# Queries, keys and rows turned into columns by DMA transposes instead of TensorE transposes

### What does this kernel compute?

```python
x = layernorm(x + causal_attention_of_one_head(x))        # head of 64
for l in range(2):                                        # DIM 1024, 8 heads of 64, WINDOW 512, HID 2730
    h = shift_token(x)                 # second half of the channels from the token before
    q, k, v = split(h @ wqkv[l])
    q, k = rotary_xpos(l2norm(q) * qs, l2norm(k) * ks)
    x = x + local_attention(q, k, v) @ wo[l]              # own window and the one before
    h = layernorm(shift_token(x)) * lg[l] + lb[l]
    a, g = split(h @ w1[l] + b1[l])
    x = x + (a * gelu(g)) @ w2[l] + b2[l]
out = layernorm(x)
```

### Which lines change?

- `QN` holds the normed queries and keys of a whole tile, 2 x 2048 columns a partition instead of 2 x 512, ordered by pairs of heads. Queries and keys of tiles 2 to 15 are turned by two DMA transposes a tile, of 128 x 2048 each, from `QN` to `QT` and `KT`. `t`, which counted as a heavy part in the spreading of parts over slots, becomes `tt`, which does not.
- The bf16 rows of tiles 8 to 15 are turned from `HB` to `HT` by four DMA transposes of 128 x 1024 a tile.
- The normed rows of tiles 2 to 15, which stand in `HT`, are turned to `H2` by four DMA transposes a tile; VectorE then applies gain and bias in place in `H2` instead of on the way out of PSUM.
- All of these are issued in SyncE's queue. Tiles 0 and 1 keep the TensorE transposes, as do the rows of tiles 0 to 7.

```diff
@@ -57,7 +57,7 @@
         return self
 
     transpose = activation = copy = mul = tensor_copy = tensor_tensor = tensor_scalar = matmul
-    scalar_tensor_tensor = tensor_reduce = bn_stats = bn_aggr = memset = dma_start = nop = matmul
+    scalar_tensor_tensor = tensor_reduce = bn_stats = bn_aggr = memset = dma_start = dma_start_transpose = nop = matmul
 
 
 class Queue:
@@ -182,7 +182,7 @@
     + [f"cw2{l}_{p}" for l in range(2) for p in range(2)]
     + [f"w1r{s}" for s in range(4)] + [f"w2r{s}" for s in range(4)] + [f"qkv{s}" for s in range(2)]
     + [f"w2t{s}" for s in range(8)]
-    + [f"hb{s}" for s in range(4)]
+    + [f"hb{s}" for s in range(4)] + [f"qt{s}" for s in range(2)] + [f"ht{s}" for s in range(4)] + ["nt"]
     + [f"{nm}{k}" for nm in ("xl", "xs", "xrl", "xrs") for k in range(4)]
 )
 
@@ -241,7 +241,7 @@
         self.QT = keep("QT", 2048, BF16)
         self.OT = keep("OT", 2048, BF16)
         self.OTG = keep("OTG", 512, BF16)
-        self.QN = keep("QN", 2 * 512, BF16)
+        self.QN = keep("QN", 2 * 2048, BF16)
         self.TB = keep("TB", 4 * 256, F32)
         self.QSK = keep("QSK", 2 * 256, F32)
         self.GR = keep("GR", 2 * 512, F32)
@@ -300,6 +300,21 @@
         return i == 0 or i >= 5
 
     PE1 = ("z", "g", "gq", "gv", "o", "h", "q", "t", "-")
+
+
+
+    @staticmethod
+    def turns_h(j):
+        return j >= NT
+
+    @staticmethod
+    def turns_n(j):
+        return j >= 2
+
+    @staticmethod
+    def turns_q(j):
+        return j >= 2
+
 
     def parts1(self, i):
         g, z, a, o = self.has(i)
@@ -329,7 +344,7 @@
             for n in range(12):
                 out += [("q", n)] + ([("ql", 2)] if n == 4 else [])
                 if 2 <= n < 10:
-                    out += [("t", n - 2)]
+                    out += [("tt" if self.turns_q(i + 2) else "t", n - 2)]
                 k = n // 2 - (1 if late else 0)
                 if late and o and n % 2 == 1 and 0 <= k < 4:
                     out += [("rb", k), ("ol", k)]
@@ -617,7 +632,7 @@
             self.tensor_gv(e, q, i + 3)
         elif part == "o":
             self.tensor_o(e, q, i, k)
-        elif part == "h":
+        elif part == "h" and not self.turns_h(i + 2):
             self.tensor_rows(e, q, i, "h", i + 2, k)
         elif part == "q":
             self.tensor_q(e, q, i + 2, k)
@@ -627,7 +642,7 @@
             self.tensor_scores(e, q, i, k)
             for v in self.values_after(i, k):
                 self.tensor_values(e, q, i, v)
-        elif part == "b":
+        elif part == "b" and not self.turns_n(i + 1):
             self.tensor_b(e, q, i, k)
         elif part == "ge":
             for v in range(self.counts(i)[0] - 2, self.counts(i)[0]):
@@ -642,7 +657,8 @@
         g, z, a, o = self.has(i)
         if a:
             q.wait_ge(S["vev"], (i + 2, 3))
-            q.wait_ge(S["qte"], (i + 2, 7))
+            if not self.turns_q(i + 2):
+                q.wait_ge(S["qte"], (i + 2, 7))
         if o:
             q.wait_ge(S["oad"], (i + 1, 3, 1))
         if g:
@@ -662,7 +678,7 @@
             q.wait_ge(S["on"], (i + 2, 3, 1))
         if g:
             q.wait_ge(S["gon"], i + 3)
-        if o:
+        if o and not self.turns_n(i + 1):
             q.wait_ge(S["nev"], (i + 1, 7))
 
     @staticmethod
@@ -878,6 +895,8 @@
             elif n == 0:
                 q.wait_ge(S["ex"], self.base[-1] - 1)
                 q.wait_ge(S["on"], (0, 3, 1))
+        elif n < 3 and self.turns_h(j):
+            self.free_after_w2(q, j - 3)
         elif n < 2:
             q.wait_ge(S["hev"], (j, 2 + n))
         elif n == 2:
@@ -886,7 +905,10 @@
             q.wait_ge(S["rp"], (j, n - 3, "sin", 1))
         else:
             q.wait_ge(S["vev"], (j, 0))
-        q.wait_ge(S["hev"], (j, k))
+        if self.turns_h(j):
+            q.wait_ge(M[f"ht{k}"], j)
+        else:
+            q.wait_ge(S["hev"], (j, k))
         q.wait_ge(M[f"qkv{use % 2}"], (j, w))
         for dc in range(DC):
             mm = e.matmul(self.bank(4 + n % 3), self.HT[:, dc * 512 + k * 128:dc * 512 + (k + 1) * 128],
@@ -903,8 +925,8 @@
             q.wait_ge(S["hev"], (j, 1))
         q.wait_ge(S["pm"], (j, m))
         for p in range(4):
-            mm = e.transpose(self.bank16(7)[:, p * 128:(p + 1) * 128],
-                             self.QN[:, (m % 2) * 512 + p * 128:(m % 2) * 512 + (p + 1) * 128], self.IDENT[:, :])
+            c = (m // 4) * 2048 + p * 512 + (m % 4) * 128
+            mm = e.transpose(self.bank16(7)[:, p * 128:(p + 1) * 128], self.QN[:, c:c + 128], self.IDENT[:, :])
         mm.then_inc(S["qtr"].sem, S["qtr"].step((j, m)))
 
     def tensor_scores(self, e, q, i, u):
@@ -928,7 +950,11 @@
                               self.QTG[64 * x:64 * x + 64, lo:512], start=True, stop=True)
         else:
             j, p = i + 2, spec[1]
-            q.wait_ge(S["qte"], (j, 7))
+            if self.turns_q(j):
+                q.wait_ge(self.M["qt0"], j)
+                q.wait_ge(self.M["qt1"], j)
+            else:
+                q.wait_ge(S["qte"], (j, 7))
             for kb, lo, hi in spec[3]:
                 k0 = ((j if kb >= 4 else j - 1) % 2) * 2048 + p * 512 + (kb % 4) * 128
                 for x in range(2):
@@ -1160,10 +1186,13 @@
         rn = self.SS[:, (n % 2) * 16 + 8:(n % 2) * 16 + 16]
         q.wait_ge(S["rp"], (j, n, "add"))
         q.wait_ge(S["pw"], (j, n))
-        if n >= 2:
-            q.wait_ge(S["qtr"], (j, n - 2))
-        e.tensor_tensor(self.QN[:, (n % 2) * 512:(n % 2 + 1) * 512].rearrange("p (h d) -> p h d", h=8),
-                        t1.rearrange("p (h d) -> p h d", h=8), rn.unsqueeze(2).broadcast_to([128, 8, 64]),
+        if j > 0 and self.turns_q(j - 1):
+            q.wait_ge(self.M[f"qt{w}"], j - 1)
+        elif j > 0:
+            q.wait_ge(S["qtr"], (j - 1, n))
+        dst = self.QN[:, w * 2048:(w + 1) * 2048].rearrange("p (a c) -> p a c", a=4)[:, :, k * 128:(k + 1) * 128]
+        e.tensor_tensor(dst.rearrange("p a (x d) -> p a x d", x=2), t1.rearrange("p (a x d) -> p a x d", a=4, x=2),
+                        rn.rearrange("p (a x) -> p a x", a=4).unsqueeze(3).broadcast_to([128, 4, 2, 64]),
                         ALU.mult).then_inc(S["pm"].sem, S["pm"].step((j, n)))
 
     def vector_unit(self, e, q, i, u):
@@ -1225,7 +1254,10 @@
     def vector_b(self, e, q, i, k):
         S, j = self.S, i + 1
         l = j // NT
-        q.wait_ge(S["ntr"], (j, k))
+        if self.turns_n(j):
+            q.wait_ge(self.M["nt"], (j, 3))
+        else:
+            q.wait_ge(S["ntr"], (j, k))
         if j > 0:
             q.wait_ge(S["am"], (j - 1, HCH - 2, "a"))
         else:
@@ -1233,8 +1265,9 @@
             q.wait_ge(S["gvm"], 2)
         for d in range(2):
             dc = 2 * k + d
-            e.tensor_scalar(self.H2[:, dc * 512:(dc + 1) * 512], self.bank16(self.bbank(i, k))[:, d * 512:(d + 1) * 512],
-                            self.cp(f"lg{l}_{dc}"), self.cp(f"lb{l}_{dc}"), ALU.mult, ALU.add).then_inc(
+            dst = self.H2[:, dc * 512:(dc + 1) * 512]
+            src = dst if self.turns_n(j) else self.bank16(self.bbank(i, k))[:, d * 512:(d + 1) * 512]
+            e.tensor_scalar(dst, src, self.cp(f"lg{l}_{dc}"), self.cp(f"lb{l}_{dc}"), ALU.mult, ALU.add).then_inc(
                 S["nev"].sem, S["nev"].step((j, dc)))
 
     def vector_add(self, e, q, i, p, k):
@@ -1384,6 +1417,8 @@
         elif i >= 0 and kind == "h" and self.has(i)[0]:
             q.wait_ge(S["gqm"], i + 3)
             q.wait_ge(S["gvm"], i + 3)
+        elif i >= 0 and self.turns_n(i):
+            q.wait_ge(self.M["nt"], (i, 3))
         elif i >= 0:
             q.wait_ge(S["ntr"], (i, 3))
         s = S["gev" if kind == "g" else "hev"]
@@ -1639,7 +1674,10 @@
         u = self.rows[(kind, t, k)]
         if u >= 4:
             kd, td, kk = self.rows[u - 4]
-            q.wait_ge(S["gtr" if kd == "g" else "htr"], (td, kk))
+            if kd == "h" and self.turns_h(td):
+                q.wait_ge(M[f"ht{kk}"], td)
+            else:
+                q.wait_ge(S["gtr" if kd == "g" else "htr"], (td, kk))
         m = M[f"hb{u % 4}"]
         dst = self.HB[:, (u % 4) * 1024:(u % 4 + 1) * 1024]
         if kind == "g":
@@ -1691,6 +1729,9 @@
 
         def load(sem, key, dst, src):
             e.dma_start(out=dst, in_=src).then_inc(M[sem].sem, M[sem].step(key, 16))
+
+        def turn(sem, key, dst, src):
+            e.dma_start_transpose(out=dst, in_=src).then_inc(M[sem].sem, M[sem].step(key, 16))
 
         for k in range(4):
             self.load_z(load, q, FIRST, k)
@@ -1709,6 +1750,7 @@
                 for h in range(HALVES):
                     for part, k in plan[h]:
                         self.sync_part(load, q, i, part, k)
+                        self.turn_part(turn, q, i, part, k)
         for k in range(4):
             self.store_out(load, q, LAST - 1, k)
         for k in range(4):
@@ -1740,6 +1782,32 @@
         elif part == "rl":
             self.load_r(load, q, i + 1, k)
```

(26 more changed lines are left out.)

### What did one profiled run look like?

One profiled execution on the slowest core, in us unless ns is written; L12 is line 12 of the kernel. 1 busy time (PEld: TensorE's weight loads), 2 busy tenths in 40 slices (PEclk: granted clock), 3 DMA queues, 4 the chain that ended last, 5 costly groups with the idle time before them and its releaser, 6 DMA issues.

```text
span 3172.5 us, 45466 instructions; the slowest of 8 cores (3120.9 to 3172.5 us)
## 1 busy us (share of the span) xinstructions
PE 2827.3 (89%) x14752; PEld 1269.1 (40%) x14752; DVE 1516.7 (48%) x2737; ACT 1124.1 (35%) x1543; POOL 503.5 (16%) x605
## 2 busy tenths in 40 slices
PE   3665799989989899899998989999999999999998
PEld 1222343434434344343433434443434444444343
DVE  3544435534465353644534445454646464545332
ACT  3434334353443534434322332424333333333110
POOL 2222211110111101111111111111212111201000
PEclk7777899999999999999999999999999999999999
DMA  8789975858568585577878775667675756665863
GB/s 179 135 164 152 218 193 173 247 144 238 171 178 259 134 237 169 161 211 195 222 194 215 190 213 174 189 212 204 207 220 184 213 174 210 185 204 154 259 193 118
DMA packets 213066, 609.89 MB, mean 192 GB/s; under 512 B 24267, under 2 KB 47391, under 8 KB 205798
## 3 DMA queue, kind: packets, MB, share of 16 engines
q10 hardware_dynamic: 103296, 269.24, 30.1%
q1 hardware_dynamic: 86326, 281.46, 27.1%
q0 software_dynamic: 23216, 56.29, 12.5%
HBM read 579.25 MB, written 123.84 MB: 222 GB/s over the span
## 4 chain that ended last, share of the span: by engine, by line
PE 72%; DMA 12%; DVE 6%; issue 4%; ACT 3%; POOL 1%; ACTq 0%; SPq 0%; DVEq 0%; POOLq 0%
PE ps L696 34%; PE ps L719 14%; PE ps L892 10%; DMA sb_W2R<-scr_w 4%; PE ps L965 4%; DMA sb_W1R<-scr_w 3%; PE ps L865 3%; PE ps L935 2%; ACT sb_PX L1465 2%; DMA sb_TB<-ROPE 1%; PE ps L807 1%; DMA dx<-sb_XL 1%; DVE sb_ST L1078 1%; DVE sb_XR L1247 1%; PE ps L953 1%
## 5 line engine op out<-in xcount | busy, mean ns | idle before, releaser
L696 PE MATMUL ps<-sb_H,sb_W1R 128*128 128x512 bf16 x5504 | 1277.0, 382 | 59.0 <-DMA sb_W1R<-scr_w 37.5
L696 PEld LDWEIGHTS ps<-sb_H,sb_W1R 128*128 128x128 bf16 x5504 | 535.5, 99 | 676.8 <-issue 90.1
L719 PE MATMUL ps<-sb_W2R,sb_U 128*128 128x512 bf16 (+1 forms) x2728 | 694.9, 391 | 63.0 <-DMA sb_W2R<-scr_w 33.1
L1355 ACT ACTIVATE sb_GR<-ps,sb_CP 128x512 f32<-128x512 f32 x352 | 242.3, 688 | 822.8 <-PE ps L696 731.6
L1465 ACT ACTIVATE sb_PX<-ps 128x1024 bf16<-128x1024 f32 (+1 forms) x372 | 367.0, 990 | 470.0 <-PE ps L935 414.6
L1071 DVE SCALAR_TENSOR_TENSOR sb_U<-ps,sb_CP,sb_GR 128x512 bf16<-128x512 f32 x352 | 259.3, 747 | 476.5 <-PE ps L696 476.3
L719 PEld LDWEIGHTS ps<-sb_W2R,sb_U 128*128 128x128 bf16 (+1 forms) x2728 | 255.5, 99 | 376.0 <-issue 139.8
L892 PE MATMUL ps<-sb_QKV,sb_HT 128*128 128x512 bf16 x1536 | 375.7, 390 | 4.0 <-DVE sb_OT L1209 4.0
L1684 POOL TENSOR_TENSOR sb_SS<-sb_SS,sb_NH 128x8 f32<-128x8 f32 x128 | 210.6, 1645 | 719.0 <-DVE sb_SS L1142 719.0
L1191 DVE TENSOR_TENSOR sb_PX<-sb_PX,sb_MASKS 128x256 bf16<-128x256 bf16 (+1 forms) x312 | 136.3, 440 | 364.3 <-ACT sb_PX L1465 361.1
L1665 POOL TENSOR_SCALAR sb_ST<-sb_ST 128x1 f32<-128x1 f32 x128 | 65.0, 508 | 1357.6 <-DVE sb_ST L1088 1357.6
(11 more groups left out here) (94 smaller groups left out, 1999.3 us busy)
## 6 DMA issues: line engine op xcount, KB each, us to landing
sb_W1R<-scr_w ACTq DMA_DIRECT2D x320, 512.0 KB, 6.3
sb_W2R<-scr_w ACTq DMA_DIRECT2D x312, 256.0 KB, 5.3
sb_QKV<-scr_qkv SPq DMA_DIRECT2D x48, 1024.0 KB, 12.8
sb_XL<-dx SPq DMA_DIRECT2D x96, 512.0 KB, 6.3
dxp<-sb_XL SPq DMA_DIRECT2D x64, 512.0 KB, 5.7
sb_XL<-dxp SPq DMA_DIRECT2D x128, 256.0 KB, 9.0
sb_XR<-dxp SPq DMA_DIRECT2D x64, 512.0 KB, 13.3
scr_w<-W POOLq DMA_DIRECT2D x40, 512.0 KB, 13.2
```

What stands on the lines that cost most here:

```text
L696: mm = e.matmul(self.bank(b, 0, wide), self.W1R[:, col + dc * per:col + dc * per + wide], self.H2[:, dc * 512:(dc + 1) * 512], start=dc == ...
L719: mm = e.matmul(self.bank(k), self.U[0:rows, c * 512 + k * 128:c * 512 + (k + 1) * 128], self.W2R[0:rows, col:col + 512], start=c == 0, st ...
L1355: e.activation(self.GR[0:hi - lo, (s % 2) * 512:(s % 2 + 1) * 512], self.bank(b, lo, hi), AF.Gelu, bias=self.cp(f"b1g{l}_{s}", lo, hi)).th ...
```

### How fast was the old version?

| | |
|---|---|
| median of 3 runs | 3176.46 us (3165.06 to 3604.23) |
| profiled execution | 3174.01 us |
| its span on the slowest core (core 6) | 3172.5 us |
| spans of the 8 cores | 3120.9 to 3172.5 us |
| TensorE matmul busy | 2827.3 us, 89% |
| VectorE busy | 1516.7 us, 48% |
| ScalarE busy | 1124.1 us, 35% |
| GpSimd busy | 503.5 us, 16% |
| chain that ended last | TensorE 72%, DMA 12%, VectorE 6%, issue 4%, ScalarE 3% |
| DMA | 609.89 MB moved, mean 192 GB/s |

### Faster or slower?

Slower: a run takes 2.8% more time than it did.

The kernel got slower: 3350.18 us median of 4 runs (3258.09 to 3537.47) against 3172.27 us for the kernel before. The ratio, taken over the runs that the slower clock of a whole die did not disturb, is 1.0278 with a 95% interval of 1.0233 to 1.0324, that is some 88 us more. The profiled execution took 3258.18 us; its slowest core is core 2.

What follows compares the result with a forecast made beforehand. TensorE was taken to bound the kernel over most of the run where rows become columns. 101 us removed - 35 not gained + 10 of waits = 76 us, so 3176 - 76 = 3100 us, range 3045 to 3215.

Steps and rivals of the forecast that it cites:

- 101 us of transposes: On TensorE: a third of row transposes (21.9 us), seven eighths of queries' and keys' (44.2) and normed rows' (34.9) removed.
- the stretch where the DMA share was already 0.91: After the late-tile stretch of projections and first feed-forward product: TensorE busy 35.08 of 40 us; 35 us mostly not gained.
- 10 us for waits that go: Ahead of query, key and normed-row transposes on TensorE: up to 17 us of waits vanish, 10 us counted as gain.
- The step that failed first: DMA transposes in SyncE's queue: at half a weight load's rate, a set takes some 26 us; latencies mostly hide.
- the slack of the rows: Before the first projection: about 18 us for transposed rows to land, only one piece needed, estimated at 2 us a slot.
- The third set: Normed rows, over 50 us slack: not hidden, as they meet second-weight loads (5.3 us to landing) with little spare.
- The way to the other side: Projections, scores, weight loads wait for quarter-rate transposes, 51 us a set, some 20 us in 14 tiles: 3355 us; slower 0.20.

### Why was the prediction wrong?

The forecast was 3100 us, a gain of 76 us; measured was a loss of 2.8%, some 88 us. DMA time below is the time of a queue's packets, summed and divided by the 16 DMA engines.

**The main cause.** Two costs, each larger than what the forecast allowed, outweigh the TensorE time that the change frees. The DMA transposes take DMA time out of proportion to their bytes, so weight loads land late: added to the kernel before, where nobody reads their results, they make it 2.85% slower (about 90 us), and TensorE's waits for weights go from 60 to 141 us, as a mean of the eight cores; in the whole change they are 136 us. And the transposes of the second layer's rows stand behind other work of the same queue, so TensorE waits for the rows: with only their issue moved to the start of the phase, the whole change costs 0.78% instead of 2.78% (63 us less).

**TensorE's transposes went as counted, but freed less time.** The forecast took 101 us of transposes off TensorE and counted it as time gained but for 35 us, in the stretch where the DMA share was already 0.91; with 10 us for waits that go, that made 76 us. By forms, 156.1 us before became 58.8 us, 97 us less. But the busy times of such groups overlap, and TensorE's busy time as a whole fell by only 21 us on core 2 (2797.5 to 2776.3 us, with some 2% of the records missing in both traces), while its idle time grew by 140 us (340.0 to 480.4), as much as its waits for weights and rows grew. Two runs give an estimate of what leaving out TensorE's transposes is worth: 2.85% with all transposes unread and TensorE's kept, 0.78% with TensorE's gone and the rows first, a difference of 2.1% or 66 us. It is an estimate only, since the rows are issued at different places in the two, and rather a high one, since the unread transposes took 419 us of DMA time where those of the change took 355.

**The step that failed first: the DMA time.** The forecast priced the transposes by when their own data would land and took them at half the rate of a plain load, 6.5 us for 256 KB. That was not far off: unread pieces of 256 KB landed in 8.7 us at the median (6.7 as plain copies), the normed rows of the change in 4.2, its rows in 13.1. It charged nothing for what they do to other transfers, except in one stretch. Measured against the same bytes as plain copies, the transposes took 419 us of all 16 DMA engines instead of 96: 90 GB/s against 393, a bit less than a quarter. The transposes show in the trace as 152,064 more packets for 37.8 MB, 248 bytes each on average, near 44 ns of an engine each (419 x 16 us / 152,064), where the copies are 20,736 packets. Both figures hold beside the other traffic of this kernel. In the whole change the same bytes took 355 us (106 GB/s), the DMA share of the stretch from 2050 to 3100 us rose from 0.65 to 0.85 and TensorE's waits for the two weight tiles on core 2 from 54.0 to 146.2 us. With plain copies in their place the kernel was 0.84% slower, with transposes 2.85%.

The Trainium skill, in Advanced Engine Details and Errata, section X-Bar Transpose (TRN2), says that transposing DMAs on trn2 are as fast as regular ones, with 350 to 400 GB/s to be expected. These runs do not agree: beside the kernel's other traffic, transposes from SBUF to SBUF got 90 GB/s and plain copies of the same bytes 393 GB/s. The Trainium skill, in DMA: Bandwidth & Descriptors, section Why small descriptors are slow (HBM only), names a fixed overhead for each small packet, 27% at 256 bytes, and says that transfers between SBUF and SBUF do not suffer the penalty. The transposes here go from SBUF to SBUF in such small packets and cost 4.4 times as much per byte as a plain copy (419 / 96); no run here shows what untransposed packets of that size would cost.

**The step that failed second: the slack of the rows.** The forecast gave the rows some 18 us before the first projection and held one piece of 256 KB to be enough. It counted slots of the program and left out SyncE's queue. In tiles 8 and 9 the four transposes come behind four stores and eight loads of 512 KB each, in tile 10 behind four stores and four loads; their issue alone took 28.22 us for tile 8, from 1501.33 us on, where TensorE stood still 18.4 us in one piece. In later tiles they stand between stores that wait for VectorE. With the four transposes issued first, they took 7.70 us to issue, no core waited for rows any more, and the kernel took 0.78% more than before instead of 2.78%. Windows of this stall in the whole change show what it does to the clock (busy by engine, granted clock, DMA share, GB/s):

```profile
1440.00:1500.00 60.00, 52.53 (x266) 21.63 (x270) 24.70 (x49) 24.12 (x30) 10.89 (x17) 0.98 0.90 210
...
1500.00:1528.00 28.00, 9.02 (x41) 3.74 (x39) 1.50 (x2) 2.75 (x4) 0.00 (x0) 0.75 0.99 266
1528.00:1532.50 4.50, 4.10 (x13) 1.61 (x14) 0.05 (x1) 0.60 (x1) 0.00 (x0) 0.64 1.12 137
...
1545.00:1560.00 15.00, 14.95 (x71) 6.78 (x70) 12.15 (x24) 3.82 (x6) 5.45 (x4) 1.00 0.72 177
```

The granted clock fell to 0.75 in the window that holds the wait and was 0.64 in the first 4.5 us of work, a mean of its two levels; then it was back at 1.00. In the chain of the whole change, one step of the projection (8 matmuls) took 3.25 us right after the stall and 1.73 us from the next on:

```profile
1501.33 26.67 DMA sb_HT<-sb_HB
1528.00 0.40 issue
1528.40 3.25 PE ps L914 x8
1531.66 5.18 PE ps L712 x24
1536.84 1.73 PE ps L914 x8
```

So this stall cost some 1.5 us beyond itself (3.25 - 1.73). Mean granted clocks of the cores are 0.932 to 0.945 after, 0.948 to 0.956 before, and 0.940 to 0.946 with the rows' transposes first.

**The third set was not the worst.** The forecast expected most of the trouble from the normed rows, because they fall in the stretch with a DMA share of 0.91. Turned alone by DMA they cost 0.14% with an interval around no change, as did queries and keys (0.29%). There the 35 and 44 us taken from TensorE roughly pay for the later weights; for the rows alone the loss is 1.7% (54 us).

**The way to the other side was named, but by another mechanism and at too large a size.** The forecast's case for a slower kernel was small pieces landing at a quarter of the rate of a load, 51 us for a set of 1 MB, with projections, scores and weights waiting. That projections and weights would wait was right. The quarter is a coincidence: in DMA time a transpose got a quarter of a plain copy's rate, but its data landed 1.3 times as late as the copy's (8.7 against 6.7 us at the median). Its time, 3355 us, assumed 20 us of waits in each of 14 tiles, 280 us. Measured on core 2 were 92 us more for weights and 48 us for rows, 140 us, and scores waited for no transpose.

What stays open: how much of the loss is the lower granted clock, how the remaining 0.78% splits among the three sets once the rows are first, and whether it is the size of the packets or the transposing itself that takes the DMA time, since the copies differ from the transposes in both. None of these was run.

### What carries over to other kernels?

A transfer that nobody waits for still has a price, and it is paid by the loads beside it: count packets and DMA time, not bytes, and set them against the share that the busiest stretches leave. Adding the new transfers unread to the old kernel measures that price by itself, and the same bytes as plain copies tell how much of it is the form. Busy time of a group of instructions is not yet time gained when the group goes. When work moves from an engine to a DMA queue that issues in order, read what stands ahead of it in that queue at the moment it is needed, and issue first what the bottleneck will wait for.

### What did the runs show of the hardware?

A transposing DMA of bf16 from SBUF to SBUF got 90 GB/s in DMA time where a plain copy of the same 256 KB pieces got 393, in packets of about 250 bytes at 44 ns of an engine each, both beside the other traffic of this kernel. Issuing one also holds the queue longer: 1.8 us at the median against 0.47 for the copy, and up to 23 us against 4.3. The rows are from the views of the two unread kinds' issues (minimum, median and maximum in ns):

```profile
L1707 SPq DMA_TRANSPOSE sb_DT<-sb_DT x144: 1231/1784/23148, 388.5 to 3118.6; - x144
```

```profile
L1707 SPq DMA_DIRECT2D sb_DT<-sb_DT x144: 464/471/4269, 387.9 to 3053.5; - x144
```
